# Rounding the second half with TensorE products by plus and minus the identity

**Trace summary.** One profiled execution on the slowest core, in us unless ns is written; L12 is line 12 of the kernel. 1 busy time (PEld: TensorE's weight loads), 2 busy tenths in 40 slices (PEclk: granted clock), 3 DMA queues, 4 the chain that ended last, 5 costly groups with the idle time before them and its releaser, 6 DMA issues.

```text
span 109.2 us, 1449 instructions
## 1 busy us (share of the span) xinstructions
PE 100.0 (92%) x448; PEld 77.7 (71%) x448; DVE 87.1 (80%) x133; ACT 82.8 (76%) x113; POOL 67.0 (61%) x91
## 2 busy tenths in 40 slices
PE   5998999699999999999999999999999999996530
PEld 2555887477888888888887888787888778785310
DVE  1699999997554648889999976666999998689891
ACT  4379789967888888888888888888889999681140
POOL 6939659999996999999999988899000000000000
PEclk9999999999999999999999999999999999999996
DMA  1678302300599957306930000000000000200002
GB/s 68 195 205 204 129 0 63 129 6 12 127 325 322 374 154 250 112 25 174 325 131 0 0 0 0 0 0 0 6 0 0 0 0 20 76 0 0 0 0 96
DMA packets 8534, 9.64 MB, mean 88 GB/s; under 512 B 1640, under 2 KB 7120, under 8 KB 8528
## 3 DMA queue, kind: packets, MB, share of 16 engines
q1 hardware_dynamic: 8256, 9.43, 27.4%
q10 hardware_dynamic: 144, 0.13, 0.3%
q0 software_dynamic: 128, 0.00, 0.1%
HBM read 9.01 MB, written 0.56 MB: 88 GB/s over the span
## 4 chain that ended last, share of the span: by engine, by line
PE 77%; DVE 18%; issue 2%; ACT 1%; DVEq 0%
PE z L819 12%; PE z L820 12%; PE z L818 12%; PE z L803 5%; PE z L804 5%; PE z L807 5%; PE y L853 4%; PE y L855 3%; PE y L854 3%; PE misc L853 3%; PE misc L855 3%; PE misc L854 3%; PE z L788 3%; DVE h_lo L522 2%; DVE h_lo L528 1%
## 5 line engine op out<-in xcount | busy, mean ns | idle before, releaser
L341 POOL TENSOR_TENSOR w_lo<-w_raw,w_hi 128x256 fp32r<-128x256 f32 (+1 forms) x23 | 31.9, 1387 | 5.5 <-ACT w_hi L413 4.0
L522 DVE TENSOR_TENSOR h_lo<-h,h_hi 128x1024 fp32r<-128x1024 f32 x16 | 20.9, 1309 | 8.1 <-ACT h_hi L423 8.0
L430 ACT ACTIVATE h<-z,bias_cols 128x512 f32<-128x512 f32 x30 | 20.2, 679 | 6.6 <-PE z L820 6.0
L528 DVE TENSOR_TENSOR h_lo<-h,h_hi 128x1024 fp32r<-128x1024 f32 x15 | 20.5, 1369 | 5.5 <-ACT h_hi L438 5.5
L420 ACT ACTIVATE h<-z,bias_cols 128x512 f32<-128x512 f32 x32 | 20.8, 685 | 3.9 <-PE z L807 3.8
L820 PE MATMUL z<-h_lo,w_hi 128*128 128x512 f32 x56 | 22.2, 397 | 0.0
L819 PE MATMUL z<-h_hi,w_lo 128*128 128x512 f32 x56 | 22.2, 397 | 0.0
L818 PE MATMUL z<-h_hi,w_hi 128*128 128x512 f32 x56 | 22.2, 396 | 0.0
L423 ACT ACTIVATE h_hi<-h 128x1024 fp32r<-128x1024 f32 x16 | 17.0, 1062 | 0.5
L351 POOL CAST w_hi<-w_raw 128x256 fp32r<-128x256 f32 (+1 forms) x19 | 16.1, 845 | 1.0 <-DMA w_raw<-in_L_cond_W_dram 1.0
L438 ACT ACTIVATE h_hi<-h 128x1024 fp32r<-128x1024 f32 x15 | 15.9, 1061 | 0.4
(11 more groups left out here) (171 smaller groups left out, 156.2 us busy)
## 6 DMA issues: line engine op xcount, KB each, us to landing
cw_bc<-cw_rows SPq DMA_DIRECT2D x8, 512.0 KB, 5.5
w_raw<-in_L_cond_W_dram SPq DMA_DIRECT2D x8, 256.0 KB, 3.2
w_raw<-in_L_cond_W_dram SPq DMA_DIRECT2D x15, 128.0 KB, 3.1
x_tok<-in_x_dram SPq DMA_DIRECT2D x2, 256.0 KB, 3.2
out_dram<-x_tok SPq DMA_DIRECT2D x1, 256.0 KB, 2.0
out_dram<-x_tok SPq DMA_DIRECT2D x2, 128.0 KB, 1.7
w_raw<-in_L_cond_W_dram ACTq DMA_DIRECT2D x1, 128.0 KB, 3.2
bias_rows<-in_L_cond_b_dram SPq DMA_DIRECT2D x2, 8.0 KB
```

Of the source, the lines that this page charges most:

```text
L341: pool.tensor_tensor(w_lo[l][:, e % SLOTS, :, :], w_raw[l][:, e % 2, :, :], w_hi[l][:, e % SLOTS, :, :].bitcast(F32), ALU.subtract).then_i ...
L430: act.activation(h2[:, slot, m, :], z2[m][:, :], ACT.Relu, bias=bias_col(2, e, m)).then_inc(h2_ready, 1)
L522: dve.tensor_tensor(h1_lo[:, slot, :, :], h1[:, slot, :, :], h1_hi[:, slot, :, :].bitcast(F32), ALU.subtract).then_inc(h1_lo_ready, 1)
L528: dve.tensor_tensor(h2_lo[:, slot, :, :], h2[:, slot, :, :], h2_hi[:, slot, :, :].bitcast(F32), ALU.subtract).then_inc(h2_lo_ready, 1)
```

**Starting point.**

| what | value |
|---|---|
| time, median of 3 runs | 111.08 us (110.93 to 111.12) |
| the profiled execution: time, span | 111.05 us, 109.2 us |
| busy: PE, DVE, ACT, POOL | 100.0, 87.1, 82.8, 67.0 us |
| granted TensorE clock, every stretch from 85 to 107 us | 1.00 |
| PE busy in 85 to 92 us, 92 to 97 us, 97 to 100 us | 7.00, 5.00, 3.00 us |
| PE busy in 100 to 102 us | 0.17 us |
| L395 on POOL, three times | 0.61, 0.61, 1.67 us |
| L464 on ACT, 128x256 from PSUM to bf16, mean | 383 ns |
| L941, three products of 256 columns | 0.49 us |

**Computes.**

```python
h1 = relu(einsum("bsh,ehm->bsem", x, W1) + b1)
h2 = relu(einsum("bsem,emn->bsen", h1, W2) + b2)
out_e = einsum("bsen,enh->bseh", h2, W3) + b3
cond = einsum("bseh,bse->bsh", out_e, cw).astype(bfloat16)       # cw: top-2 of the softmax gate
x_q = (cond.astype(float32) / s_in).astype(float8_e4m3fn)
k_q = (kernel.astype(float32) / s_k).astype(float8_e4m3fn)
y = (x_q.astype(float32) @ k_q.astype(float32)) * (s_in * s_k)
out = x + (y.astype(bfloat16) + bias)
```

**Patch.** The second half's rounding leaves VectorE in part. The quotient in the second pair of banks is left open, VectorE writes the rounder as bf16 (`r_bf`), and TensorE adds it and subtracts it in place by products with plus and minus the identity (`unit_diag`). ScalarE copies the result to `cond_q`. The marks `nan_q` of the second half move from ScalarE to VectorE. The first piece's sum goes ahead of the second piece's mixing, five products of zeros stand ahead of the quotient, and GpSimd makes the two identities ahead of the diagonals and of `k_v`.

```diff
--- before.py
+++ after.py
@@ -13,6 +13,7 @@
 
 P = 128
 WARM_UP = 6
+FILL = 5
 EPS = 1e-6
 EXPONENT_BITS = 0x7F800000
 F8_LEAST_NORMAL = 2.0 ** -6
@@ -154,6 +155,8 @@
         inv_left = sb("inv_left", [P, DIAGONALS], F32)
         inv_bf = sb("inv_bf", [P, DIAGONALS], BF16)
         inv_diag = sb("inv_diag", [P, DIAGONALS, P], BF16)
+
+        unit_diag = sb("unit_diag", [P, 2, P], BF16)
         one = sb("one", [P, 2], F32)
         s_both = sb("s_both", [P, 1], F32)
         k_raw = sb("k_raw", [P, H], BF16)
@@ -166,7 +169,9 @@
         q_v = sb("q_v", [P, 2, N], F32)
         q_m = sb("q_m", [P, 2, N], I32)
         q_r = sb("q_r", [P, 2, N], F32)
-        q_s = sb("q_s", [P, 2, N], F32)
+        q_s = sb("q_s", [P, 1, N], F32)
+
+        r_bf = sb("r_bf", [P, N], BF16)
         cond_q = sb("cond_q", [P, 2, N], BF16)
         nan_q = sb("nan_q", [P, 2, N], BF16)
         k_a, k_v, k_r, k_s = (sb(n, [P, H], F32) for n in ("k_a", "k_v", "k_r", "k_s"))
@@ -243,12 +248,13 @@
             sem(n) for n in ("cond_ready", "qa_ready", "qv_ready", "qm_ready", "qr_ready", "qs_ready", "cond_q_ready"))
 
         piece_chain = [sem("piece_chain0"), sem("piece_chain1")]
-        MIXED, ROUNDED = 2, 6
+        MIXED, ROUNDER = 2, 5
         diag_ready = sem("diag_ready")
 
         v_ps = [sem("v_ps0"), sem("v_ps1")]
-        v_again_ps = [sem("v_again_ps0"), sem("v_again_ps1")]
-        nan_ready = [sem("nan_ready0"), sem("nan_ready1")]
+        rounded_ps = [sem("rounded_ps0"), sem("rounded_ps1")]
+        piece_q_ready = sem("piece_q_ready")
+        nan_ready = sem("nan_ready")
         y_ps = [sem("y_ps0"), sem("y_ps1")]
         y_bf_ready = [sem("y_bf_ready0"), sem("y_bf_ready1")]
         y_out_ready = [sem("y_out_ready0"), sem("y_out_ready1")]
@@ -261,7 +267,7 @@
         y_bank = {(0, 0): y[(U - 2) % RING], (1, 0): z2[0], (1, CUT): z2[1]}
         last_y = {0: y[(U - 1) % RING], CUT: y[U % RING]}
         v_bank = {0: y[(U - 3) % RING], CUT: y[(U - 2) % RING]}
-        v_again_bank = {0: z1[0], CUT: z1[1]}
+        rounded_bank = {0: z1[0], CUT: z1[1]}
 
         def out_parts(h, c0, c1):
 
@@ -390,6 +396,8 @@
             pool.tensor_tensor(inv_lo[:, :], inv_rest[:, :], inv_err[:, :], ALU.add).then_inc(scales_ready, 1)
             pool.tensor_tensor(s_both[:, :], scales[:, 0:1], scales[:, 1:2], ALU.mult).then_inc(scales_ready, 1)
 
+            pool.tensor_copy(unit_diag[:, 0, :], ident[:, :]).then_inc(diag_ready, 1)
+            pool.tensor_scalar(unit_diag[:, 1, :], ident[:, :], -1.0, None, ALU.mult).then_inc(diag_ready, 1)
             link(pool.tensor_copy(inv_left[:, 0:1], inv_hi[:, 0:1].bitcast(F32)))
             for i in range(DIAGONALS):
                 pool.tensor_scalar(inv_diag[:, i, :], ident[:, :], inv_left[:, i:i + 1], None, ALU.mult).then_inc(diag_ready, 1)
@@ -457,11 +465,14 @@
             relu2(1)
             high2(1)
 
-            def nan_marks(h, c0, c1, n):
-
-                act.wait_ge(qv_ready if h == 0 else v_again_ps[n - 1], 1)
-                v = q_v[:, 0, :] if h == 0 else v_again_bank[c0][:, 0:c1 - c0]
-                act.activation(nan_q[:, h, c0:c1], v, ACT.Copy, scale=BF16_OVERFLOW).then_inc(nan_ready[h], 1)
+            def first_marks():
+
+                act.wait_ge(qv_ready, 1)
+                act.activation(nan_q[:, 0, :], q_v[:, 0, :], ACT.Copy, scale=BF16_OVERFLOW).then_inc(nan_ready, 1)
+
+            def rounded(h, c0, c1, n):
+                act.wait_ge(rounded_ps[n - 1], 1)
+                act.activation(cond_q[:, h, c0:c1], rounded_bank[c0][:, 0:c1 - c0], ACT.Copy).then_inc(piece_q_ready, 1)
 
             def scaled_result(h, c0, c1, n):
                 act.wait_ge(y_ps[h], n)
@@ -472,9 +483,6 @@
                 act.wait_ge(scales_ready, 2)
                 act.wait_ge(cond_ready, 1)
                 act.activation(q_a[:, 0, :], cond_out[:, 0, :], ACT.Copy, scale=inv_lo[:, 0:1]).then_inc(qa_ready, 1)
-
-            def first_marks():
-                nan_marks(*PIECES[0])
 
             for s in range(2, U - 1):
                 if s == FIRST_END + 4:
@@ -494,7 +502,7 @@
                 act.activation(h2[:, slot, m, :], z2[m][:, :], ACT.Relu, bias=bias_col(2, e, m)).then_inc(h2_ready, 1)
 
             for piece in PIECES[1:]:
-                nan_marks(*piece)
+                rounded(*piece)
             for piece in PIECES[1:]:
                 scaled_result(*piece)
 
@@ -744,35 +752,26 @@
                 dve.wait_ge(v_ps[n], 1)
                 step(n, exponent(v_bank[c.start][:, 0:c.stop - c.start], q_m[:, 1, c]))
 
+            def marks_piece(n):
+
+                c = ends[n]
+                step(n, dve.tensor_scalar(nan_q[:, 1, c], v_bank[c.start][:, 0:c.stop - c.start], BF16_OVERFLOW, None, ALU.mult))
+
             def rounder_piece(n):
                 c = ends[n]
-                dve.wait_ge(piece_chain[n], done[n])
-                step(n, rounder(q_m[:, 1, c], q_r[:, 1, c]))
-
-            def rounded_up_piece(n):
-                c = ends[n]
-                dve.wait_ge(piece_chain[n], done[n])
-                step(n, dve.tensor_tensor(q_s[:, 1, c], v_bank[c.start][:, 0:c.stop - c.start], q_r[:, 1, c], ALU.add))
-
-            def quantized_piece(n):
-                c = ends[n]
-                dve.wait_ge(piece_chain[n], done[n])
-                step(n, dve.tensor_tensor(cond_q[:, 1, c], q_s[:, 1, c], q_r[:, 1, c], ALU.subtract))
+                dve.wait_ge(piece_chain[n], done[n] - 1)
+                step(n, rounder(q_m[:, 1, c], r_bf[:, c]))
 
             mix_piece(0)
             add(U - 2)
-            mix_piece(1)
             dve.wait_ge(summed, U - 4)
             cond_piece(0)
+            mix_piece(1)
             cond_piece(1)
-            exponent_piece(0)
-            rounder_piece(0)
-            exponent_piece(1)
-            rounded_up_piece(0)
-            rounder_piece(1)
-            quantized_piece(0)
-            rounded_up_piece(1)
-            quantized_piece(1)
+            for n in range(2):
+                exponent_piece(n)
+                marks_piece(n)
+                rounder_piece(n)
 
             for h, c0, c1, n in PIECES[1:]:
                 y_part, x_part, bias = out_parts(h, c0, c1)
@@ -885,13 +884,16 @@
             early_layer2(1)
             def last_layer(h, c0, c1, n):
 
-                pe.wait_ge(nan_ready[h], n)
+                if h == 0:
+                    pe.wait_ge(nan_ready, 1)
+                else:
+                    pe.wait_ge(piece_chain[n - 1], ROUNDER)
                 for c in range((c1 - c0) // P):
                     cols = slice(c0 + c * P, c0 + (c + 1) * P)
                     y_cols = y_bank[h, c0][:, c * P:(c + 1) * P]
                     pe.matmul(y_cols, nan_q[:, h, cols], zeros[:, :], start=True, stop=False)
                     if c == 0:
-                        pe.wait_ge(cond_q_ready if h == 0 else piece_chain[n - 1], 1 if h == 0 else ROUNDED)
+                        pe.wait_ge(cond_q_ready if h == 0 else piece_q_ready, n)
                     last = pe.matmul(y_cols, cond_q[:, h, cols], k_q[:, :], start=False, stop=True)
                 last.then_inc(y_ps[h], 1)
 
@@ -935,22 +937,35 @@
                     if k == MT - 1:
                         last.then_inc(l3_done, 1)
 
-            def quotient(to, c0, c1, done):
+            def quotient(to, c0, c1, whole):
 
                 for i in reversed(range(DIAGONALS)):
                     last = pe.matmul(to[c0][:, 0:c1 - c0], inv_diag[:, i, :], cond_out[:, 1, c0:c1],
-                                     start=i == DIAGONALS - 1, stop=i == 0)
-                last.then_inc(done, 1)
-
-            pe.wait_ge(diag_ready, DIAGONALS)
+                                     start=i == DIAGONALS - 1, stop=whole and i == 0)
+                return last
+
+            def round_in_place(c0, c1, n):
+
+                pe.wait_ge(piece_chain[n - 1], ROUNDER)
+                for i in range(2):
+                    last = pe.matmul(rounded_bank[c0][:, 0:c1 - c0], unit_diag[:, i, :], r_bf[:, c0:c1],
+                                     start=False, stop=i == 1)
+                last.then_inc(rounded_ps[n - 1], 1)
+
+            pe.wait_ge(diag_ready, DIAGONALS + 2)
+
+            pe.wait_ge(h2_ready, U * MT)
+            for _ in range(FILL):
+                pe.matmul(z2[0][:, :], warm[:, 0:P], warm[:, :], start=True, stop=True)
             pe.wait_ge(mixed, U - 1)
             for _, c0, c1, n in PIECES[1:]:
                 pe.wait_ge(piece_chain[n - 1], MIXED)
-                quotient(v_bank, c0, c1, v_ps[n - 1])
+                quotient(v_bank, c0, c1, True).then_inc(v_ps[n - 1], 1)
             pe.wait_ge(h1_ready, U * MT)
             for _, c0, c1, n in PIECES[1:]:
-                quotient(v_again_bank, c0, c1, v_again_ps[n - 1])
-            pe.wait_ge(h2_ready, U * MT)
+                quotient(rounded_bank, c0, c1, False)
+            for _, c0, c1, n in PIECES[1:]:
+                round_in_place(c0, c1, n)
```

**Predicted.** TensorE was taken to set the time until about 100 us, then a chain through VectorE. Minus 0.1 us in the tail and plus 0 to 0.8 in the middle, likeliest plus 0.5 in sum, gave 111.5 us, range 110.75 to 112.0.

**Effect.** The edit hardly moved the run time (+0.46%).

The kernel before took 111.07 us (median of 20 runs, 110.80 to 111.33), the changed one 111.73 us (20 runs, 111.01 to 112.75). The ratio is 1.0046, with a 95% interval of 1.0027 to 1.0066, so the change made the kernel slower, by 0.66 us in the medians and by 0.57 us in the means of all 20 executions (111.07 and 111.64 us). Every ratio in this text leaves out the executions that took over 1.5% more than the fastest of their kernel, here the one of 112.75 us, without which the means differ by 0.52 us.

What follows compares the result with a forecast made beforehand.

Steps and rivals of the forecast that it cites:

- a gain of 0.1 us at the end: Tail after about 100 us: VectorE's last rounder done about 1.1 us earlier, replacement steps cost about 1.0 us, about 0.1 us gained.
- the identities, made ahead of `k_v`, delay it: Middle, on GpSimd: about 1.1 us of identity work ahead of `k_v`, only 0.26 us spare, steps stretched beside VectorE's subtractions.
- VectorE waits 0.9 to 1.8 us: Middle: VectorE's expected wait for `k_v`, passed on through `cond_out` to the marks, which TensorE needs at 88.26 us.
- TensorE stalls by 0 to 0.8 us: Middle: the time lost when the delayed marks reach TensorE, plus 0 to 0.8 us; a 1.5 us delay stalls it some 0.5.
- 1.1 us of work: GpSimd ahead of `k_v`: making both identities takes about 1.1 us; staying near that without new stretching would give 110.8 us.
- a delay of VectorE of up to about 0.9 us costs nothing: Middle: marks done at 87.22 us, needed by TensorE at 88.26 us, so a delay up to about 0.9 us is free.
- the granted clock is 1.00 there already, so I count nothing for them: Tail: the products of zeros fill a stretch where TensorE idles, with the clock already 1.00; counted as nothing.

**Why the prediction was right, and what it missed.**

The forecast was 111.5 us, slower by 0.5 us at the likeliest; measured were 111.73 us, slower by 0.66 us in the medians and 0.57 us in the means. The kernel became slower for two reasons of like size in the means: GpSimd's identities ahead of `k_v` make 8 of 20 executions about 1.04 us longer (0.42 us), and the ten instructions that the products of zeros add to TensorE's program lengthen the part of the time that lies outside the recorded instructions (0.32 us). The first was forecast, the second was not.

"Span" is here the part of an execution from its first to its last recorded instruction, and "outside" the rest of its time. Beside the experiments some executions of every kernel, that before too, lose about 1.5 us at their start; they are called late starts and left aside where it is said.

The tail. The forecast was a gain of 0.1 us at the end: VectorE's rounding over sooner, identity products and a copy on ScalarE in its place. Right: from the start of the first piece's mixing to the end of the last VectorE instruction the tail takes 6.80 us instead of 6.90. With the identities made after `k_v` and the products of zeros left out, so that both costs are gone, the median without late starts was 110.86 us (7 executions) against 110.98 us (22 of the kernel before).

GpSimd. The forecast was that the identities, made ahead of `k_v`, delay it because 0.26 us is spare and VectorE's subtractions stretch GpSimd's steps, so that VectorE waits 0.9 to 1.8 us; that the delay passes through `cond_out` to ScalarE's marks; and that TensorE stalls by 0 to 0.8 us. Right in mechanism, with the upper ends too low. In the changed kernel's trace VectorE waited 1.08 us for `k_v` and TensorE lost 0.28 us. In a trace of the changed kernel without the products of zeros VectorE waited 1.96 us and TensorE lost 1.18 us, at the low parts of `h` and at the marks. Adding only the two identities to the kernel before brought a wait of 1.94 us in the traced execution (a late start; one with the identities made late waited 0.39 us), and making them twice left no execution with the short span. The delay is not one number because GpSimd's steps fall differently beside the subtractions from execution to execution: the second identity took 0.55 us in one trace and 1.50 us in another, so the pair 0.84 or 1.79 us, where the forecast reckoned with 1.1 us of work. The forecast's step that a delay of VectorE of up to about 0.9 us costs nothing held: in the kernel before the marks were done at 87.22 us and the product that needs them started at 88.26 us, and of these 1.04 us some 0.14 us are the hand-off (88.40 to 88.54 us in the changed kernel); VectorE read `k_v` 1.17 us later than before with the products of zeros and 2.06 us later without them, and TensorE lost 0.28 and 1.18 us.

In the changed kernel 8 of 20 executions have spans of 110.1 to 110.2 us instead of about 109.1. None of these 8 has a trace. With the products cut to 8 columns and moved to the start of TensorE's program, an execution with a span of 110.2 us does have one: VectorE waited 1.96 us for `k_v` and TensorE lost 1.08 us. And spans of 109.7 to 110.3 us come with the early identities alone: the kernels that make no identities, or make them after `k_v`, had no such span in 106 executions, those that make them ahead of it 26 in 78. So the longer group comes from GpSimd's identities.

The products of zeros. "the granted clock is 1.00 there already, so I count nothing for them" is the step that failed. The clock is 1.00 in the trace (14 of 70 other executions of the kernel before had a mean under 0.98), and the work of these products costs nothing that shows, but their instructions do. The five products and their weight loads bring TensorE's program from 904 to 914 products and loads, and with 914, wherever the ten stand and however short they are, 37 of 66 executions spend more than 1.9 us outside the span, up to 3.3 us; with 904 or fewer none of 106 did. With the products cut from 512 to 8 columns it was 8 of 12, with them moved to the start of the program 5 of 12, with them left out 0 of 12. Put into the kernel before (906 in all), the five full products brought it in 2 of 12, with at most 2.02 us outside. So the ten instructions in the changed program are shown as the cause, and neither their work nor their place. That it is the length of the program fits all ten kernels, but is not shown by itself: no run made the program longer by anything else. Both traced executions with a long time outside (2.8 and 2.4 us) show a fourth 16 KB packet of instructions about 2 us behind the last recorded instruction, which none of the other traces has. That the end of the execution waits for that packet is inferred from the two coming together. Counted from the start of the span, the packet's record ends slightly later than the time that was measured (113.85 against 113.60 us, 112.88 against 112.64 us), so it isn't shown how it holds the end, nor for which engine it is, nor why only part of the executions have it.

The Trainium skill ("Runtime: NRT & Kernel Launch", section "Instruction fetch mechanics") says that a sequencer fetches its program in blocks of 16 KiB, that crossing such a boundary costs one bump of a DMA tail, mostly hidden, and that a branch out of the window in store has to wait for a fetch. The packets of these traces have that size (three of 0.05 MB together). Whether a boundary at the end of this program is where "mostly hidden" fails, no run here shows.

The sum in the means of all 20 executions: outside the span 2.13 - 1.81 = 0.32 us, where 1.81 us is the mean of 70 other executions of the kernel before; in the span 8 of 20 executions longer by 1.04 us (110.14 against 109.10), which is 0.42 us; and all executions shorter by 0.16 us (109.10 against 111.07 - 1.81 = 109.26, reckoned and not measured), the tail's gain and scatter. That is 0.58 us, and 0.57 us were measured; the terms are taken so that they must add up, so this is a division of the loss and no test of it. The terms that were forecast come to 0.42 - 0.16 = 0.26 us, half of the 0.5 us. That 111.5 us lay so near to 111.73 us is in part luck: the cost that was not seen made up for what the forecast had too much.

The two causes do not simply add. In the changed kernel all 8 executions with a span of 109.0 us or less spent over 2.1 us outside, of the 12 others only 3 over 1.9 us. And taken away alone, neither cause gave its share back: without late starts the mean was 111.58 us with the identities made late (7 executions) and 111.54 us without the products of zeros (9), against 111.64 us for the changed kernel; with both taken away it was 110.87 us (7). The numbers are few, and why one loss hides part of the other stays open.

**What to carry to other kernels.**

An instruction put ahead of others on an engine that seems to have ended early delays all that follows on it: ask who reads the last result of that engine, and how much is spare there. Where the time of a kernel scatters, split each run into its span and the rest: a loss outside the span is not in any row of the span's instructions, and a few more instructions in a program can be its cause. A product that does nothing is still an instruction. And when a change is slower for two reasons, taking away one of them can look like no help at all.

**What the runs showed of the hardware.**

GpSimd can be held by VectorE's subtraction of two SBUF operands for nearly its whole length: a GpSimd step of one element per partition took 1.26 us beside a subtraction of 1.23 us, where the same kind of step took 0.19 us alone. So a small shift of GpSimd's steps can grow by about a subtraction, as the second identity's 0.55 us grew to 1.50 us. The Trainium skill ("SBUF — State Buffer", section "Who interferes with whom") says that a VectorE instruction with two SBUF inputs contends with a GpSimd instruction that reads SBUF and that the one which starts second is blocked until the first ends. The traces agree on the blocking. Which of two started first the records don't always tell: in the kernel before a GpSimd instruction that starts at 72.03 us by its record is stretched from 0.61 to 1.67 us beside a subtraction that starts at 72.08 us.

Part of an execution's time can lie outside all recorded instructions and vary by 1.5 us from one execution to the next (1.8 to 3.3 us for the changed kernel with the identities made late, which has 914 products and loads in TensorE's program), while the same kernel with ten fewer stays within 0.1 us (1.77 to 1.86 us).
